# Layer-0 recurrence with its sums on TensorE, a channel-major h and chunkwise router logits

**Trace summary.** The page is one execution under the profiler, slowest core; times in us unless marked ns, Lnnn a source line. Parts: engine busy times, 40 slices in busy tenths (PEclk is TensorE's granted clock), DMA queues, the critical chain, the costliest instruction groups (busy, mean ns, idle before and its releaser), DMA issues.

```text
span 1556.8 us, 21726 instructions
## 1 busy us (share of the span) xinstructions
PE 1224.4 (79%) x5989; PEld 1040.0 (67%) x5990; DVE 743.5 (48%) x1250; ACT 563.4 (36%) x1010; POOL 806.2 (52%) x568
## 2 busy tenths in 40 slices
PE   0123535998899988856499999999799999999991
PEld 0012434777777767756399899888687878788880
DVE  7999867879887875315511311212222231312220
ACT  4434324333434435433122422333344343433430
POOL 5656506658677675400333453464656556474551
PEclk9999998999999999955599999999999999999996
DMA  6243323464555656573322252252545434253422
GB/s 210 88 135 110 133 81 91 109 188 92 164 132 147 194 148 195 117 229 116 95 81 71 81 133 81 88 143 82 142 142 136 121 123 129 90 148 108 108 89 34
DMA packets 63767, 190.78 MB, mean 123 GB/s; under 512 B 6800, under 2 KB 14992, under 8 KB 53392
## 3 DMA queue, kind: packets, MB, share of 16 engines
q1 hardware_dynamic: 43472, 143.72, 26.8%
q0 software_dynamic: 17920, 41.95, 14.6%
q10 hardware_dynamic: 2304, 4.20, 0.7%
HBM read 253.02 MB, written 46.92 MB: 193 GB/s over the span
## 4 chain that ended last, share of the span: by engine, by line
PE 54%; DVE 16%; issue 9%; DMA 9%; POOL 5%; ACT 2%; PEld 2%; DVEq 1%; POOLq 1%; PEldq 0%; ACTq 0%; SPq 0%
PE bank L1095 20%; PE bank L1118 20%; PE bank L1009 9%; DMA out<-yo,idx 4%; PE bank L909 3%; DMA out<-yb,idx 3%; DMA rgu<-gu 2%; DVE A_nf L1235 1%; DVE A_dd L1229 1%; DVE A_db L1201 1%; DVE A_nf L1201 1%; PEld bank L922 1%; DVE A_nb L1201 1%; POOL wcl L637 1%; POOL wdn L585 1%
## 5 line engine op out<-in xcount | busy, mean ns | idle before, releaser
L637 POOL TENSOR_TENSOR wcl<-wrw,wch 128x1024 fp32r<-128x1024 f32 x128 | 320.1, 2508 | 365.7 <-ACT wch L848 365.5
L1611 DVE SCALAR_TENSOR_TENSOR htl<-bank,hth 128x512 fp32r<-128x512 f32 (+1 forms) x256 | 130.9, 553 | 517.5 <-ACT hth L866 517.5
L866 ACT ACTIVATE hth<-bank 128x512 fp32r<-128x512 f32 (+1 forms) x256 | 111.7, 489 | 445.4 <-PE bank L1095 445.4
L1095 PE MATMUL bank<-XTh,wch 128*128 128x512 f32 (+2 forms) x640 | 227.2, 355 | 15.9 <-issue 7.5
L1095 PE MATMUL bank<-XTl,wch 128*128 128x512 f32 (+2 forms) x640 | 223.6, 349 | 0.0
L1095 PE MATMUL bank<-XTh,wcl 128*128 128x512 f32 (+2 forms) x640 | 223.6, 349 | 0.0
L1118 PE MATMUL bank<-wch,hth 128*128 128x512 f32 x512 | 201.9, 394 | 9.2 <-DVE bank L1637 4.2
L1118 PE MATMUL bank<-wch,htl 128*128 128x512 f32 x512 | 201.2, 393 | 0.0
L1118 PE MATMUL bank<-wcl,hth 128*128 128x512 f32 x512 | 200.7, 392 | 0.0
L1009 PE MATMUL bank<-wgu,xth 128*128 x592 | 170.2, 411 | 17.9 <-issue 10.3
L1095 PEld LDWEIGHTS bank<-XTh,wch 128*128 128x128 f32 x640 | 122.5, 191 | 34.9 <-issue 19.8
(11 more groups left out here) (223 smaller groups left out, 2115.6 us busy)
## 6 DMA issues: line engine op xcount, KB each, us to landing
rgu<-gu SPq DMA_DIRECT2D x42, 2048.0 KB
wrw<-wc SPq DMA_DIRECT2D x64, 1024.0 KB, 4.8
rdn<-dn SPq DMA_DIRECT2D x41, 1024.0 KB
A_kT<-fs_t SPq DMA_DIRECT2D x16, 256.0 KB, 2.9
x_rows<-x SPq DMA_DIRECT2D x4, 1024.0 KB, 6.4
ek_d<-A_ek SPq DMA_DIRECT2D x16, 256.0 KB, 3.3
eu_d<-A_e SPq DMA_DIRECT2D x16, 256.0 KB, 3.5
hbuf<-h_rows SPq DMA_DIRECT2D x4, 1024.0 KB, 4.8
```

The source lines that it names most:

```text
L637: g.tensor_tensor(half_of(wcl, p), half_of(wrw, p), half_of(wch, p).bitcast(F32), ALU.subtract)\
L866: s.activation(hth[p][:, c:c + n], HB[h][:, 0:n], ACT.Relu).then_inc(f_hh, 1)
L1095: last = m.matmul(HB[h][:, 0:n], w1c(w, wp)[:, k, sub * P:(sub + 1) * P], a[:, xp, k, c:c + n], start=(k == 0 and i == 0), stop=(k == KD - ...
L1611: v.scalar_tensor_tensor(htl[p][:, c:c + n], HB[h][:, 0:n], 0.0, hth[p][:, c:c + n].bitcast(F32), ALU.max, ALU.subtract).then_inc(f_hl, 1)
```

**Old kernel.**

| what | value |
|---|---|
| median of three runs | 1553.94 us |
| the profiled execution's own time, and its span | 1558.52 us, 1556.8 us |
| busy over the span: PE, PEld, DVE, ACT, POOL | 1224.4, 1040.0, 743.5, 563.4, 806.2 us |
| DVE busy in 60 to 100 us, 100 to 150 us | 39.90 of 40, 49.83 of 50 us |
| PE busy in 60 to 100 us, 100 to 150 us | 6.17 of 40, 15.79 of 50 us |
| POOL busy in 100 to 150 us | 29.52 of 50 us |
| ACT busy in 100 to 150 us | 19.59 of 50 us |

**Reference program.**

```python
tf = sigmoid(sum(time_emb))                       # one number per batch
decay = exp(-exp(w)) * (0.5 + 0.5 * tf)           # per batch and channel
ek = exp(min(k, 30.0)); ekv = ek * v              # here k = v = fside
nf, df = lax.scan(step, init, (ekv_t, ek_t))      # a = a * decay + ekv ; b = b * decay + ek
nb, db = lax.scan(step, init, (ekv_t, ek_t), reverse=True)
euk = exp(min(u + k, 30.0))
num = nf + nb - ekv + euk * v
den = df + db - ek + euk
h = sigmoid(x) * num / max(den, 1e-8) * (0.8 + 0.2 * tf)
# layer 0: router on h, then the experts, whose sum is added to x
hn = h * rsqrt(mean(h * h) + 1e-6) * D ** -0.5 * router_scale
logits = hn @ gate_w                              # 512 x 8, softmax, top 2
```

**Modification.** For each chunk the forward scan, the bonus term and the backward scan are summed by three f32 matmuls into one PSUM bank, once for the denominator and once for the numerator: identity times bonus, identity times forward, and a diagonal of the decay times the backward scan shifted by one step. The two clips and the bonus product go to GpSimd. VectorE keeps the four scans, and makes bound, ratio and h from the PSUM banks, in channel-major form with x handed over transposed. TensorE takes the logits from that tile, accumulated over the four channel chunks, and turns it once into token-major rows, which ScalarE copies. The mean-square's root is made with Ln and Exp. The loops over batches are written out.

```diff
-        x_rows = at(32, "x_rows", [P, NT, D], F32)
+        sgT = at(32, "sgT", [P, NQ, T], F32)
...
-        for n, deep in (("kT", 2), ("e1", 2), ("e20", 2), ("e21", 2), ("ek", 2), ("ekv", 2), ("nb", 2), ("db", 2),
-                        ("dv", 2), ("rat", 2), ("nf", 4), ("df", 4), ("dd", 4), ("r0", 4)):
+        for n, deep in (("kT", 4), ("e1", 2), ("e20", 4), ("e21", 2), ("ek", 2), ("ekv", 2), ("e2k", 4), ("nf", 2),
+                        ("nb", 2), ("df", 2), ("db", 2), ("dm", 2), ("r0", 2), ("t", 2), ("hT", 4)):
...
+        NUM, DEN = [bank[2], bank[3]], [bank[5], bank[6]]
...
-            def inverse_check(q, n):
+            def bonus(q):
+                p = q % 2
+                pl.wait_ge(s_e1, q + 1)
+                static_wait(pl, s_db, q - 1)
+                static_wait(pl, s_eko[p], 16 * (q // 2))
+                g.tensor_scalar(cA["ek"][:, p, :], cA["e1"][:, p, :], E30, None, ALU.min).then_inc(s_ek, 1)
+                static_wait(pl, s_nb, q - 1)
+                pl.wait_ge(s_ek, q + 1)
+                g.tensor_tensor(cA["ekv"][:, p, :], cA["ek"][:, p, :], cA["kT"][:, q % 4, :], ALU.mult)\
+                 .then_inc(s_ekv, 1)
+                pl.wait_ge(s_e20, q + 1)
+                g.tensor_scalar(cA["e20"][:, q % 4, :], cA["e20"][:, q % 4, :], E30, None, ALU.min).then_inc(s_e2c, 1)
+                static_wait(pl, s_np, q - 3)
+                pl.wait_ge(s_e2c, q + 1)
+                g.tensor_tensor(cA["e2k"][:, q % 4, :], cA["e20"][:, q % 4, :], cA["kT"][:, q % 4, :], ALU.mult)\
+                 .then_inc(s_e2k, 1)
+            def inverse_check(q):
                 pl.wait_ge(s_r0, q + 1)
-                g.tensor_tensor(cA["df"][:, n, :], cA["dd"][:, n, :], cA["r0"][:, n, :], ALU.mult).then_inc(s_t, 1)
-            def stage_a(b, first):
-                for ct in range(KD):
-                    p, q = ct % 2, b * KD + ct
-                    pl.wait_ge(s_dd, q + 1)
-                    static_wait(pl, s_num, q - 1)
-                    g.tensor_tensor(cA["dv"][:, p, :], cA["dd"][:, ct, :], cA["kT"][:, p, :], ALU.mult)\
-                     .then_inc(s_dv, 1)
-                    if not (first and ct < 2):
-                        inverse_check(q - 2, (ct + 2) % 4)
-                    pl.wait_ge(s_nb, q + 1)
-                    g.tensor_tensor(cA["nf"][:, ct, :], cA["nf"][:, ct, :], cA["nb"][:, p, :], ALU.add)\
-                     .then_inc(s_s1, 1)
-                    pl.wait_ge(s_db, q + 1)
-                    g.tensor_tensor(cA["df"][:, ct, :], cA["df"][:, ct, :], cA["db"][:, p, :], ALU.add)\
-                     .then_inc(s_s2, 1)
-                    pl.wait_ge(s_s2, q + 1)
-                    g.tensor_tensor(cA["dd"][:, ct, :], cA["df"][:, ct, :], cA["dd"][:, ct, :], ALU.add)\
-                     .then_inc(s_den, 1)
...
+                static_wait(pl, s_rat, q - 1)
+                g.tensor_tensor(cA["t"][:, q % 2, :], cA["dm"][:, q % 2, :], cA["r0"][:, q % 2, :], ALU.mult)\
+                 .then_inc(s_t, 1)
+            for q in range(NQ + 3):
+                if q >= 3:
+                    inverse_check(q - 3)
+                if q < NQ:
+                    bonus(q)
...
+            def diagonal(q):
+                b, ct = divmod(q, KD)
+                s.activation(diag[:, q, :], ident[:, :], ACT.Copy, scale=dec0[:, b, ct:ct + 1]).then_inc(s_diag, 1)
+            def sigmoid_x(b):
+                act.wait_ge(s_x[b], 16)
+                s.activation(sgT[:, b * KD:(b + 1) * KD, :], sgT[:, b * KD:(b + 1) * KD, :], ACT.Sigmoid)\
+                 .then_inc(s_sig, 1)
...
+            def h_part(q):
+                b, ct = divmod(q, KD)
+                act.wait_ge(s_tr, q + 1)
+                s.activation(h_rows[:, b * TB:(b + 1) * TB, ct * P:(ct + 1) * P], quad(TR[q % 2]), ACT.Copy)\
+                 .then_inc(s_h, 1)
...
+            exps(0)
+            exps(1)
+            act.wait_ge(s_const, 8)
+            act.wait_ge(s_vset, 17)
+            for n in range(NQ + 3):
+                if n + 2 < NQ:
+                    exps(n + 2)
+                if n < NQ:
+                    diagonal(n)
+                if n in (1, 5):
+                    for b in range(n // 2, n // 2 + 2):
+                        sigmoid_x(b)
+                    s.preload_act_table_set("natural_log_exp_and_others")
+                if 1 <= n <= NQ:
+                    first_inverse(n - 1)
+                if n >= 3:
+                    h_part(n - 3)
+                if n >= 7:
+                    square(n - 7)
+            for j in range(NQ - 4, NT):
+                square(j)
...
-            s.activation(rms[:, :], rstd[:, :], ACT.Sqrt).then_inc(s_rms, 1)
+            s.activation(rms[:, :], rstd[:, :], ACT.Ln).then_inc(s_rms, 1)
+            act.wait_ge(s_rms, 1)
+            s.activation(rms[:, :], rms[:, :], ACT.Exp, scale=-0.5).then_inc(s_rms, 1)
...
-            for q in range(NQ + 8):
-                if 7 <= q < NT + 7:
-                    pe.wait_ge(s_h, (q - 7) // TB * KD + KD)
-                    turn_h(0, q - 7)
-                if 2 <= q < NQ + 2:
-                    pe.wait_ge(s_rat, q - 1)
-                    static_wait(pe, s_h, q - 3)
-                    turn_rows(TR[q % 2], lambda j: cA["rat"][:, q % 2, j * P:(j + 1) * P]).then_inc(s_tr, 1)
-                if q >= 8:
-                    logits(0, q - 8)
...
+            def sums(q):
+                p = q % 2
+                for sum_, own, s_own, fwd, s_fwd, bwd, s_bwd, s_free, s_sum in (
+                        (DEN[p], "e20", s_e2c, "df", s_df, "db", s_db, s_dm, s_dp),
+                        (NUM[p], "e2k", s_e2k, "nf", s_nf, "nb", s_nb, s_hT, s_np)):
+                    static_wait(pe, s_free, q - 1)
+                    pe.wait_ge(s_own, q + 1)
+                    m.matmul(sum_[:, :], ident[:, :], cA[own][:, q % 4, :], start=True, stop=False,
+                             skip_group_check=True)
+                    pe.wait_ge(s_fwd, q + 1)
+                    m.matmul(sum_[:, :], ident[:, :], cA[fwd][:, p, :], start=False, stop=False,
+                             skip_group_check=True)
+                    pe.wait_ge(s_diag, q + 1)
+                    pe.wait_ge(s_bwd, q + 1)
+                    m.matmul(sum_[:, 0:T - 1], diag[:, q, :], cA[bwd][:, p, 1:T], start=False, stop=True,
+                             skip_group_check=True).then_inc(s_sum, 1)
+            def logits_and_rows(q):
+                b, ct = divmod(q, KD)
+                pe.wait_ge(s_hT, q + 1)
+                for j in range(TB):
+                    n = b * TB + j
+                    last = m.matmul(LGS[0][:, n * E:(n + 1) * E], cA["hT"][:, q % 4, j * P:(j + 1) * P],
+                                    gate0s[:, ct, :], start=(q == 0 and j == 0), stop=False, skip_group_check=True)
+                last.then_inc(s_lg, 1)
+                static_wait(pe, s_h, q - 1)
+                turn_rows(TR[q % 2], lambda j: cA["hT"][:, q % 4, j * P:(j + 1) * P]).then_inc(s_tr, 1)
+            for q in range(NQ + 3):
+                if q >= 3:
+                    logits_and_rows(q - 3)
+                if q < NQ:
+                    sums(q)
...
-            def scans(b, ct):
-                p, q = ct % 2, b * KD + ct
-                d = dec[:, 0, :, :].rearrange("p b c -> p (b c)")[:, bass.ds(q, 1)]
-                dve.wait_ge(s_e1, q + 1)
-                static_wait(dve, s_eko[p], 16 * (2 * b + ct // 2))
-                v.tensor_scalar(cA["ek"][:, p, :], cA["e1"][:, p, :], E30, None, ALU.min).then_inc(s_ek, 1)
-                v.scalar_tensor_tensor(cA["ekv"][:, p, :], cA["e1"][:, p, :], E30, cA["kT"][:, p, :],
-                                       ALU.min, ALU.mult).then_inc(s_ekv, 1)
+            def num_scan(q, way, reverse, done):
+                dve.wait_ge(s_ekv, q + 1)
+                static_wait(dve, s_np, q - 1)
+                b, ct = divmod(q, KD)
+                scan(cA[way][:, q % 2, :], cA["ekv"][:, q % 2, :], dec[:, 0, b, ct:ct + 1], reverse).then_inc(done, 1)
+            def den_scan(q, way, reverse, done):
                 dve.wait_ge(s_ek, q + 1)
-                dve.wait_ge(s_e20, q + 1)
-                v.scalar_tensor_tensor(cA["dd"][:, ct, :], cA["e20"][:, p, :], E30, cA["ek"][:, p, :],
-                                       ALU.min, ALU.subtract).then_inc(s_dd, 1)
-                dve.wait_ge(s_ekv, q + 1)
-                scan(cA["nf"][:, ct, :], cA["ekv"][:, p, :], d, False).then_inc(s_nf, 1)
-                scan(cA["nb"][:, p, :], cA["ekv"][:, p, :], d, True).then_inc(s_nb, 1)
-                scan(cA["df"][:, ct, :], cA["ek"][:, p, :], d, False).then_inc(s_df, 1)
-                scan(cA["db"][:, p, :], cA["ek"][:, p, :], d, True).then_inc(s_db, 1)
-            def num_den(q, ct):
-                dve.wait_ge(s_s1, q + 1)
-                v.tensor_tensor(cA["nf"][:, ct, :], cA["nf"][:, ct, :], cA["dv"][:, ct % 2, :], ALU.add)\
-                 .then_inc(s_num, 1)
```

(186 more changed lines are left out.)

54 lines of the change are left out of this document (19 added, 35 removed).

**Outcome.** The edit saved 3.9% of the run time.

| | before | after |
|---|---|---|
| median, us | 1557.2 (1552.41 to 1562.26, 4 runs) | 1495.85 (1495.52 to 1501.14, 4 runs) |
| ratio of the times | | 0.9605, 95% interval 0.9582 to 0.9628 |
| span of the profiled execution, us | 1556.8 | 1499.4 |
| first forward scan starts, us | 12.33 | 13.16 |
| last forward scan starts, us | 171.90 | 126.40 |

The kernel became 3.95% faster. The profiled execution of the changed kernel, 1501.14 us, is the slowest of its four; the other three took 1495.52 to 1495.93 us, so a stall that its rows show may be absent from them. In the profiled executions routing starts 58.80 us earlier, and what follows takes 1.40 us more, so the whole difference of 57.4 us lies in the stage that was changed.

A forecast was written before the change was run, and what follows sets the result against it. VectorE was taken to bound the stage before routing: first scan at 13.5 us, 16 x 7.7 = 123 us, 4 us sigmoids, 13 us tail, so routing near 154 instead of 205; less 3 us for stalls, 1506 us, range 1488 to 1530.

The forecast's parts named there:

- VectorE paces the stage: Stage before routing: VectorE is the bound, busy nearly all of the 11.06 us from one chunk to the next.
- Where VectorE's time came from: Stage before routing: a two-SBUF-operand multiply took 1.59 us on VectorE while GpSimd worked; none is left there after the change.
- 7.6 us of VectorE a chunk: Scan stage after the change: four scans, 4.7 us together, and four elementwise operations, about 2.9 us, on VectorE.
- 4 us for sigmoids and table loads between the chunks: Scan stage: some 4 us for sigmoids and table loads, added to 16 chunks of 7.7 us.
- GpSimd under 6 us: Each chunk: GpSimd's three multiplies of 1.27 us and two clips, estimated at under 6 us.
- TensorE barely below VectorE, 7.2 us a chunk: Each chunk: six f32 matmuls, estimated 5.2 us, with transposes and logits about 7.2 us, barely below VectorE.
- The argument against a slow TensorE: Half clock would give 14 us chunks, kernel about 1590 us; against it, 0.22 us pitch was reached with TensorE mostly idle.
- the price of a matmul: TensorE in the scan stage: 0.87 us per f32 matmul of 512 columns, from a 0.22 us pitch for 128 columns.
- The tail of 13 us: Between the last chunk and routing: 13 us for the last inverse, h, turn and squares.

**Why the prediction was right in its outcome and off in several terms.**

The forecast was 1506 us, faster by about 48 us, within 1488 to 1530; measured were 1495.85 us and a ratio of 0.9605. The main cause is as forecast: the first stage, which works through 16 chunks of 128 channels by 512 steps, was paced by VectorE, the change shortened VectorE's work on a chunk from 11.06 to 6.91 us, the work that went to TensorE and GpSimd fits almost beneath that, and the time saved reached the end. Routing starts 58.80 us earlier, at 146.35 us where the forecast had 154, and the stages behind took about the same (1351.65 and 1353.05 us).

Point by point:

- **VectorE paces the stage.** Right. VectorE was busy 49.83 of 50 us of the stage before. Cutting GpSimd's three additions to one column left VectorE's own list of operations as long as it was but shortened two of its instructions by 1.79 us together; the chunk fell by 2.15 us to 8.91, and routing came 32.40 us earlier.
- **Where VectorE's time came from.** The forecast priced the remaining operations by what they cost and noted that a multiply of two SBUF operands is slow beside GpSimd. It gave that contention no size of its own. The run with the additions cut showed it: 2.15 of the 4.15 us a chunk. With the additions cut, the multiply fell from 1590 to 728 ns and the one-operand bound from 1352 to 424 ns. The other 2.00 us is left for the shorter list; no run shows it alone. The Trainium skill states in GPSIMD Engine Reference, section 1 (Specifications), that GpSimd shares its SBUF interfaces with VectorE, with contention for VectorE instructions in a two-port mode or with two SBUF inputs. The trace agrees for two SBUF inputs: the multiply has them, and took 1590 ns beside the additions and 728 without. The bound has one SBUF operand and was lengthened as well; whether it ran in a two-port mode, no row shows. In the changed kernel, where VectorE reads PSUM beside at most one SBUF operand, the same steps stay at 680 and 667 ns with GpSimd over 90% busy.
- **7.6 us of VectorE a chunk.** Too long: 6.91 measured. Four scans of 1.2 us and four operations of 0.74 us, from which the forecast started, even make 7.8. The four scans and four other operations were added by their durations, but back to back they overlap: a scan of 1.21 us is followed by the next operation after 1.13 us (74.81 to 75.94), and an operation of 0.67 us after 0.58.
- **4 us for sigmoids and table loads between the chunks.** Too short: the 15 chunks took 113.24 - 15 x 6.91 = 9.59 us more than undisturbed ones. The two chunks in which ScalarE made sigmoids took 13.71 and 8.62 us, 6.80 and 1.71 more than 6.91; the first two, still without ratios, took 2.14 us less together. ScalarE had also waited 5.12 us for a store just before the first sigmoids, and no run separates the two. The last 3.22 us are 0.22 for GpSimd's late product and 3.00 for a stall that was not foreseen: ScalarE waited 8.20 us for a store of exponentials behind a 1 MB copy of x, and in the chunk after it VectorE waited 0.48 us for TensorE, whose granted clock had been 0.50. With the copies of x moved out of the stage, ScalarE's longest wait for such a store after 30 us fell to 2.86 us and routing came 4.12 us earlier. These two misses, 7.6 for 6.91 and 4 for 9.59, partly cancel: 16 x 7.7 + 4 = 127 us were forecast from the first scan to the end of the last chunk, and 113.24 us to the last chunk's start plus 6.9 for it, some 120, were measured.
- **GpSimd under 6 us.** Wrong. Its clips, for which the forecast had no row, take 1485 ns each, and its round is 7.20 us, above VectorE's 6.91. It did not matter at first, since GpSimd works ahead; with the copies of x moved out of the stage, VectorE waited for it in each of the last chunks, at 7.20 us a chunk. With GpSimd's clips left out every late chunk took 6.9 us and routing came 7.17 us earlier, though the kernel's time, ratio 0.9596 against 0.9605, did not move beyond the spread.
- **TensorE barely below VectorE, 7.2 us a chunk.** Right in kind, 0.8 us too high. Two more matmuls a chunk, 1.72 us, made it the pace at 8.15 us, so its work is 6.43 us. Transposes and logits together take 1.28 us, not 2.0; the matmul of 512 f32 columns was forecast at 0.87 us and measured at 0.86, which the next point shows to be luck.
- **The argument against a slow TensorE was unsound, and the price of a matmul was luck.** The forecast took the 0.22 us between transposes of 128 columns in the first stage before as the full rate, and four times that for a matmul of 512. But 0.22 us was the slow rate: four such transposes took 1.09 us there, and 0.60 us in the expert stage of the same kernel (the line below). A rate half as fast and half as many entries cancelled, for a transpose is one entry in the profile and a matmul of 512 f32 columns is two. TensorE did run at the full rate in the undisturbed chunks (busy 28.34 of 30 us, granted clock 1.00). Where it had stood idle 3.16 us, the next two entries took 2.07 us instead of 1.10, the granted clock was 0.50, and matmuls followed each other by 1.71 us. So the slow TensorE that the forecast argued away was real, but it lasted some 5 us there.

```profile
302.72 0.60 PE L909 MATMUL bank<-ident,ga 128*128 128x128 f32 x4
```

- **The tail of 13 us.** Right: 146.35 us minus 6.91 us for the last chunk minus its start at 126.40 leaves 13.04 us. Of the old tail, the turning of tiles one by one is shown: with that way to the logits taken out of the kernel before, VectorE's idle time ahead of routing fell from 14.80 to 5.16 us, and routing came 9.65 us earlier, 7.88 against the kernel with only its loops written out.
- **The loops written out** were given no time in the forecast, and have none that shows: alone they measured a ratio of 1.0001 (0.9983 to 1.0018).

What stays open: the changed kernel's timed runs lie between 1495.52 and 1501.14 us, and the rest of the kernel behind routing varies by some 6 us between the profiled executions of the six kernels that choose the same experts (1348.89 to 1355.17 us), so gains of 4 to 7 us in the stage could not be told in the total. Whether the stall of 3.00 us is in the other executions of the changed kernel is not shown.

**What to carry to other kernels.**

Price an operation on the engine that limits a stage by the distance between the starts of back-to-back instructions, and look whether the same form has two durations in the profile: a VectorE instruction that is two or three times as long while GpSimd runs is time that comes back when either engine's operands change, as 2.15 us of 4.15 did here. When work is moved off the limiting engine, sum up the round of every receiver with a measured row for each operation, and look for small stores issued right behind large transfers, which can stall a shorter round, as the 8.20 us did here. Each operand of 512 f32 columns that TensorE added up in PSUM cost 0.86 us of TensorE, and the sum took no SBUF read from VectorE.

**What the runs showed of the hardware.**

- One and the same VectorE instruction took 424 or 1352 ns (one SBUF operand, f32, 512 columns) and 728 or 1590 ns (two SBUF operands), by whether GpSimd added tiles beside it: in the chunk from 117.36 us of the kernel before, the two instructions that started during such an addition ended 0.29 and 0.55 us after it. The scans, with one SBUF operand and one in PSUM, stayed at 1.20 to 1.22 us in both.
- A clip of 512 f32 columns took 1485 ns on GpSimd and 420 on VectorE without contention; a multiply 1271 ns on GpSimd and 0.68 us on VectorE with one operand in PSUM. The bound took VectorE 667 ns from PSUM and 424 ns from SBUF without contention.
- An f32 matmul of 512 columns stands in the profile as two entries, with 0.86 us from one matmul to the next. After TensorE had waited 3.16 us, two entries that otherwise took 1.10 us took 2.07, the granted clock from 111.80 to 117.00 us was 0.50 (the lower of two levels, 1.2 of 2.4 GHz), and the distance was 1.71 us.
- The clock column reads 1.00 also for 184 to 203 us of the kernel before, where TensorE was busy all of 19 us and four transposes took 1.09 us, and for 14.00 to 18.50 us of the changed kernel, where two entries took 2.04 and 2.07 us. There the distance between instructions showed the slow pace and the column did not; why is not shown.
